# A causal attention and FFN kernel: the FFN pipeline starts one slot later, the third weight part moves one slot, and the tail has its own rows

## The edit

- `LEAD` is 7 and not 6: the gate and up products of FFN tile 0 are in slot 10 and not in slot 9, and every later FFN tile follows. There are 30 slots and not 29. Seven and not eight gate tiles share a slot with attention, and nine and not eight run alone.
- The slots in which x is quantised move by one for most tiles.
- The third weight part (`DOWN`) is quantised in slots 2 to 7 and not 1 to 6. The ten turned units go to slots 3 to 10 and not 3 to 9; units 5 and 6 both use `X_BANK`, beside the attention work, and the spare bank is no longer used.
- In the tail, the last two tiles have their sum before the norm in rows of their own (`xv`, which is free by then), and the last down product has a bank of its own. VectorE takes the norm statistics of tiles 13 and 14 after it has split the turned h of tile 15.
- The last tile's second norm: ScalarE takes the square root of the variance, VectorE the reciprocal, and VectorE subtracts the mean and multiplies in one instruction. Before, ScalarE added eps, GpSimd took the power -0.5, and ScalarE centred and scaled in two instructions.

```diff
-LEAD = 6
+LEAD = 7
-X_SLOT = (7, 8, 9, 10, 11, 11, 12, 12, 13, 13, 14, 14, 15, 15, 16, 17)
+X_SLOT = (8, 9, 10, 11, 11, 12, 12, 13, 13, 14, 14, 15, 15, 16, 16, 17)
...
-UNITS_BESIDE = {3: (0,), 4: (1,), 5: (2,), 6: (3,), 7: (4,), 8: (6,)}
-UNITS_LAST = {7: (5,), 8: (7,), 9: (8, 9)}
+UNITS_BESIDE = {3: (0,), 4: (1,), 5: (2,), 6: (3,), 7: (4,), 8: (5,), 9: (6,)}
+UNITS_LAST = {9: (7,), 10: (8, 9)}
...
-UNIT_BANK = (X_BANK,) * 5 + (SPARE_BANK, X_BANK, P_BANK, WORK_BANK, OUT_BANK)
+UNIT_BANK = (X_BANK,) * 7 + (P_BANK, WORK_BANK, OUT_BANK)
...
-DOWN_MAX_SLOT, DOWN_DIVIDE_SLOT, DOWN_SIZE_SLOT, DOWN_ADD_SLOT, DOWN_ROUND_SLOT = 1, 3, 5, 5, 6
+DOWN_MAX_SLOT, DOWN_DIVIDE_SLOT, DOWN_SIZE_SLOT, DOWN_ADD_SLOT, DOWN_ROUND_SLOT = 2, 4, 6, 6, 7
...
-            return (psC if tile == LAST - 1 else psO)[:, 0:H]
+            return (psC if tile == LAST - 1 else psO if tile < LAST else score_bank(0))[:, 0:H]
+
+        def nz_of(tile):
+
+            return nz2[:, :] if tile < LAST - 1 else xv[:, LAST - tile, :]
...
-                if EARLY < s <= LAST + LN2 + LEAD:
+                if EARLY < s < LAST + LN2 + LEAD:
                     root(s)
...
+                if m3 == LAST:
+
+                    act.wait_ge(rstd_set, roots_at(LAST + 1))
+                    act.activation(minus_root[:, :], rstd1(LAST), ACT.Copy, scale=-1.0).then_inc(sign_turned, 1)
+                    act.activation(table_probe[:, :], eps[:, :], ACT.Sqrt)
...
+                if m6 == LAST:
+                    act.wait_ge(ln2, after(LAST, 3))
+                    act.activation(deviation_of_last[:, :], mv2(LAST)[:, 1:2], ACT.Sqrt,
+                                   bias=eps[:, :]).then_inc(last_deviation_set, 1)
...
+            def last_result():
+                dve.wait_ge(last_deviation_set, 1)
+                dve.reciprocal(root_of_last[:, :], deviation_of_last[:, :]).then_inc(last_root, 1)
+                dve.wait_ge(last_root, 1)
+                dve.tensor_scalar(z1[:, :], nz_of(LAST), mv2(LAST)[:, 0:1], root_of_last[:, :],
+                                  ALU.subtract, ALU.mult).then_inc(last_row, 1)
...
-                if m6 is not None and at_end:
-                    residual2(m6)
-                    stats2(m6)
-                    moments2(m6)
+                if m5 == LAST:
+                    norm2(LAST - 2)
+                    norm2(LAST - 1)
+                if m6 == LAST:
+                    norm2(LAST)
+                    last_result()
...
-                    if m5 != LAST - 1:
-
-                        pe.wait_ge(ln2, after(m6 if m5 < LAST else m6 - 1, 3, 1))
+                    if m5 < LAST - 1:
+
+                        pe.wait_ge(ln2, after(m6, 3, 1))
```

More of the change, by code:

```diff
@@ L136, in program @@
         st1, st2 = sb("st1", [P, 6]), sb("st2", [P, 6])
+        minus_root, root_of_last, deviation_of_last = (sb(n, [P, 1]) for n in ("minus_root", "root_of_last", "deviation_of_last"))
         moments = sb("moments", [P, SLOTS, 2, 2])
@@ L222, in program @@
         h_quant, h_quant_end = sem("h_quant"), sem("h_quant_end")
+        sign_turned, last_deviation_set, last_root, last_row = sem("sign_turned"), sem("last_deviation_set"), sem("last_root"), sem("last_row")
         hT_moved = sem("hT_moved")
@@ L247, in program @@
         w_size = tuple(size.bitcast(F32) for size in w_size_r)
-        winv = sb("winv", [P, 3, DW // BLOCK])
+        winv = xq[:, X_SLOTS - 2:X_SLOTS, :].rearrange("p a n -> p (a n)")[:, 0:3 * DW // BLOCK].rearrange("p (a n) -> p a n", a=3)
         wscale = c2[:, :, :].rearrange("p a n -> p (a n)")[:, 0:3 * DW // BLOCK].rearrange("p (a n) -> p a n", a=3)
@@ L567, in store @@
             def store(tile):
-                wait(sp, x2_done, after(tile))
-                sp.dma_start(out_v[tile], x2[:, tile % 2, :]).then_inc(stored[tile % 2], 16)
+                if tile < LAST:
+                    wait(sp, x2_done, after(tile))
+                    sp.dma_start(out_v[tile], x2[:, tile % 2, :]).then_inc(stored[tile % 2], 16)
+                else:
+                    sp.wait_ge(last_row, 1)
+                    sp.dma_start(out_v[tile], z1[:, :]).then_inc(stored[tile % 2], 16)
             for s in range(SLOTS):
@@ L793, in centre2 @@
                 wait(act, x2_done, after(tile - 2))
-                act.activation(c2[:, tile % 2, :], nz2[:, :], ACT.Identity, scale=-1.0, bias=mv2(tile)[:, 0:1]).then_inc(c2_set, 1)
+                act.activation(c2[:, tile % 2, :], nz_of(tile), ACT.Identity, scale=-1.0, bias=mv2(tile)[:, 0:1]).then_inc(c2_set, 1)
             def result(tile):
@@ L893, in step_alone @@
                     gated(m3)
+                if m3 == LAST:
+                    act.wait_ge(rstd_set, roots_at(LAST + 1))
+                    act.activation(minus_root[:, :], rstd1(LAST), ACT.Copy, scale=-1.0).then_inc(sign_turned, 1)
+                    act.activation(table_probe[:, :], eps[:, :], ACT.Sqrt)
                 for m in x_at_slot(s):
                     size_of_x(m)
-                if m6 is not None and m4 != LAST:
+                if m6 is not None and m4 != LAST and m6 != LAST:
                     norm2(s)
-                if m7 is not None:
+                if m6 == LAST:
+                    act.wait_ge(ln2, after(LAST, 3))
+                    act.activation(deviation_of_last[:, :], mv2(LAST)[:, 1:2], ACT.Sqrt,
+                                   bias=eps[:, :]).then_inc(last_deviation_set, 1)
+                if m7 is not None and m7 != LAST:
                     result(m7)
@@ L1027, in residual2 @@
             def residual2(tile):
-                wait(dve, c2_set, after(tile - 1))
+                if tile < LAST - 1:
+                    wait(dve, c2_set, after(tile - 1))
                 dve.wait_ge(down_done, after(tile))
-                dve.scalar_tensor_tensor(out=nz2[:, :], in0=nx1[:, tile % N_SLOTS, :], scalar=rstd1(tile),
+                if tile == LAST:
+                    dve.wait_ge(sign_turned, 1)
+                    dve.scalar_tensor_tensor(out=nz_of(tile), in0=nx1[:, tile % N_SLOTS, :], scalar=minus_root[:, :],
+                                             in1=down_bank(tile), op0=ALU.mult, op1=ALU.subtract).then_inc(ln2, 1)
+                    return
+                dve.scalar_tensor_tensor(out=nz_of(tile), in0=nx1[:, tile % N_SLOTS, :], scalar=rstd1(tile),
                                          in1=down_bank(tile), op0=ALU.mult,
@@ L1035, in stats2 @@
                 wait(dve, ln2, after(tile, 3, 1))
-                dve.bn_stats(st2[:, :], nz2[:, :]).then_inc(ln2, 1)
+                dve.bn_stats(st2[:, :], nz_of(tile)).then_inc(ln2, 1)
             def moments2(tile):
@@ L1040, in moments2, with norm2 @@
                 dve.bn_aggr(mv2(tile), st2[:, :]).then_inc(ln2, 1)
+            def norm2(tile):
+                residual2(tile)
+                stats2(tile)
+                moments2(tile)
+            def last_result():
[4 more added lines that the diff above has]
+                                  ALU.subtract, ALU.mult).then_inc(last_row, 1)
             def residual1(tile):
@@ L1189, in step_alone @@
                 m3, m4, m5, m6 = (tile_at(s, lag) for lag in (GATE, H_QUANT, DOWN_AT, LN2))
-                at_end = m4 == LAST or m5 == LAST
+                at_end = m4 == LAST or m5 == LAST or m6 == LAST
                 if m6 is not None and not at_end:
```

## What the kernel has to compute

```python
def attn(x, Wq, bq, Wk, bk, Wv, bv, Wo, bo):          # x: 8 x 2048 x 256
    q = (x @ Wq + bq) / 16
    k, v = x @ Wk + bk, x @ Wv + bv
    scores = where(causal, q @ k.T, -inf)
    return softmax(scores) @ v @ Wo + bo

def fp4_quant_dequant(x):                              # blocks of 16 along the last axis
    scale = max(max(abs(block)) / 6, 1e-12)
    return nearest_of([0, .5, 1, 1.5, 2, 3, 4, 6], x / scale) * scale

def ffn(x, w_gate, w_up, w_down):                      # 256 -> 704 -> 256
    lin = lambda a, w: fp4_quant_dequant(a) @ fp4_quant_dequant(w).T
    return lin(silu(lin(x, w_gate)) * lin(x, w_up), w_down)

x = layernorm(x + attn(x, ...))                        # (x - mean) / sqrt(var + 1e-5)
x = layernorm(x + ffn(x, ...))
```

## Baseline

| | before |
|---|---|
| median of 3 runs | 294.08 us (292.75 to 295.28) |
| the profiled execution's own time | 293.74 us |
| its span, slowest of 8 cores | 291.9 us (cores: 287.9 to 291.9) |
| PE (TensorE matmul) busy | 272.8 us, 93% |
| DVE (VectorE) busy | 223.8 us, 77% |
| ACT (ScalarE) busy | 161.1 us, 55% |
| POOL (GpSimd) busy | 145.8 us, 50% |
| granted TensorE clock | 0.995 to 0.999 of full speed on all cores |

### One profiled run, no edit

How to read it: one execution, slowest core, us unless ns; L and a number is a source line. 1 busy time by engine, 2 the same in 40 slices (tenths; PEclk the granted TensorE clock), 3 DMA queues, 4 the chain that set the end, 5 groups by cost and what they waited for, 6 DMA issues and landing times.

```text
span 291.9 us, 5157 instructions; the slowest of 8 cores (287.9 to 291.9 us)
## 1 busy us (share of the span) xinstructions
PE 272.8 (93%) x1873; PEld 253.5 (87%) x1873; DVE 223.8 (77%) x497; ACT 161.1 (55%) x344; POOL 145.8 (50%) x154
## 2 busy tenths in 40 slices
PE   5798999999889999999999999999999999999963
PEld 3687778898878998899999989989999999999952
DVE  0268799997967867879695785875659999898893
ACT  2245464654365857394764847729354555555443
POOL 3027995236203473847469272580464744554512
PEclk9999999999999999999999999999999999999998
DMA  4790010101000000000000000000000000000001
GB/s 96 207 312 7 0 39 1 36 2 36 2 0 1 6 6 0 2 10 2 4 6 2 27 2 0 27 2 26 6 0 27 20 18 20 18 18 29 31 18 56
DMA packets 9196, 8.21 MB, mean 28 GB/s; under 512 B 1553, under 2 KB 8914, under 8 KB 9170
## 3 DMA queue, kind: packets, MB, share of 16 engines
q1 hardware_dynamic: 8352, 7.87, 8.9%
q10 hardware_dynamic: 818, 0.00, 0.2%
HBM read 5.31 MB, written 2.10 MB: 25 GB/s over the span
## 4 chain that ended last, share of the span: by engine, by line
PE 56%; DVE 27%; ACT 6%; issue 4%; DMA 3%; POOL 2%; SPq 0%; DVEq 0%; ACTq 0%; POOLq 0%
PE psS L1235 10%; PE psS L1239 9%; PE psS L1236 9%; PE psO L1235 6%; PE psO L1239 6%; PE psO L1236 6%; DMA y_in<-in_L_attn_y_all 3%; DVE chunk_max L1108 3%; DVE pT_lo L998 2%; PE psA L1379 2%; PE psA L1428 2%; ACT probs L844 2%; DVE hamax L1019 2%; DVE ffn L1063 2%; DVE z L1049 1%
## 5 line engine op out<-in xcount | busy, mean ns | idle before, releaser
L1235 PE MATMUL psO<-v_hi,pT_hi 128*128 128x256 f32 x136 | 39.6, 291 | 0.9 <-DVE pT_lo L998 0.7
L1236 PE MATMUL psO<-v_lo,pT_hi 128*128 128x256 f32 x136 | 38.5, 283 | 0.0
L1239 PE MATMUL psO<-v_hi,pT_lo 128*128 128x256 f32 x136 | 38.5, 283 | 0.0
L439 POOL TENSOR_TENSOR xq<-xq,xscale 128x256 f32<-128x256 f32 x16 | 10.2, 638 | 49.8 <-DVE xq L433 49.8
L844 ACT ACTIVATE probs<-psS,exp_bias 128x128 f32<-128x128 f32 (+15 forms) x16 | 18.7, 1168 | 27.9 <-DVE exp_bias L1120 27.9
L1235 PE MATMUL psS<-wgu_hi,xT_hi 128*128 128x352 f32 x96 | 32.1, 334 | 0.2 <-DVE xT_lo L1009 0.2
L1235 PE MATMUL psS<-yT_hi,qT_hi 128*128 128x512 f32 (+3 forms) x80 | 30.7, 383 | 1.5 <-DVE v_lo L1003 0.7
L502 POOL TENSOR_TENSOR hq<-ffn,hscale 128x704 f32<-128x704 f32 x15 | 20.9, 1390 | 21.2 <-DVE ffn L484 20.3
L1239 PE MATMUL psS<-wgu_hi,xT_lo 128*128 128x352 f32 x96 | 31.0, 323 | 0.0
L1236 PE MATMUL psS<-wgu_lo,xT_hi 128*128 128x352 f32 x96 | 31.0, 323 | 0.0
L1239 PE MATMUL psS<-yT_hi,qT_lo 128*128 128x512 f32 (+3 forms) x80 | 28.9, 361 | 0.0
(11 more groups left out here) (219 smaller groups left out, 870.2 us busy)
## 6 DMA issues: line engine op xcount, KB each, us to landing
y_in<-in_L_attn_y_all SPq DMA_DIRECT2D x8, 256.0 KB, 8.1
out<-x SPq DMA_DIRECT2D x16, 128.0 KB, 1.7
hq<-in_L_ffn_w_down SPq DMA_DIRECT2D x1, 704.0 KB, 8.9
ffn<-in_L_ffn_w_gate SPq DMA_DIRECT2D x1, 640.0 KB, 8.5
ffn<-in_L_ffn_w_up SPq DMA_DIRECT2D x1, 640.0 KB, 9.4
hT_x<-hT SPq DMA_DIRECT2D x12, 32.0 KB, 1.8
probs<-in_L_attn_Wq SPq DMA_DIRECT2D x1, 256.0 KB, 4.0
probs<-in_L_attn_Wk SPq DMA_DIRECT2D x1, 256.0 KB, 6.1
```

Of the source, the lines that this page charges most:

```text
L439: eng.tensor_tensor(blocks(xq[:, m % X_SLOTS, :]), blocks(xq[:, m % X_SLOTS, :]), spread(xscale[:, m % 2, :], H // BLOCK), ALU.mult).then_ ...
L1235: pe.matmul(dst, a_hi, b_hi, start=first, stop=False)
L1236: pe.matmul(dst, a_hi, b_lo, start=False, stop=False)
L1239: return pe.matmul(dst, a_lo, b_hi, start=False, stop=last)
```

## Measured

Slower: a run takes 2.6% more time than it did.

| | before | after |
|---|---|---|
| median | 293.73 us (292.75 to 295.28, 4 runs) | 302.07 us (299.83 to 302.78, 4 runs) |
| ratio | | 1.0259, 95% interval 1.0211 to 1.0307 |
| profiled execution's own time | 293.74 us | 302.63 us |
| spans of the cores | 287.9 to 291.9 us | 294.7 to 300.8 us |
| granted TensorE clock of the cores | 0.995 to 0.999 | 0.976 to 0.987 |

The kernel became 2.6% slower. Timed a second time beside the kernel before, as part of the experiments, it was at 299.7 against 293.38 us, a ratio of 1.0237 (1.0189 to 1.0284). The ratios are those on record for the runs, and differ a little from the quotients of the medians (1.028 for the first pair).

What follows compares the result with a forecast made beforehand. The prediction took TensorE to bound the kernel from about 100 to 268 us. It put slots 3 to 9 at zero and summed 294.08 - 0.65 - 0.1 = 293.3 us, range 290.8 to 295.8.

Steps and rivals of the forecast that it cites:

- the term for slots 3 to 9: Slots 3 to 9, where TensorE has gaps: later third weight part relieves VectorE, slot 9 keeps gaps; zero, give or take 2 us.
- 0.5 us of gaps: Slot 9: without the gate and up products that filled it, it keeps gaps like slot 8's, perhaps 0.5 us more.
- strongest way to the slower side: Slot 9 without FFN work idles TensorE 2 us or more, never absorbed: 296 us; slower by over 1% had chance 0.11.
- the moved tile to cost nothing there: FFN-only slots: moving one FFN tile there removes no matmul and TensorE is full, so no gain and no cost.
- 0.65 us for the chain of the last norm: Tail, last moments to last scaling: 1.65 us becomes an estimated 1.0 us with the new chain, 0.65 us less.
- 0.1 us in its sum: Tail: last down product could start 0.3 us earlier, but two later norms hold back the last norm; 0.1 us subtracted.

Runs made afterwards that it cites:

- run 20: Not a label of a run: the text says that TensorE "had run 20 matmuls of one column in 3.2 us", on core 7 with the filled wait.

## Afterwards

### Why the prediction was wrong

The prediction was 293.3 us, no change, with a range of 290.8 to 295.8 us. Measured were 302.07 us, and 299.7 us a second time, against 293.7 and 293.4 us before. In what follows the mark of a slot is the start of ScalarE's copy of the slot's V tile, and the length of a slot is the time from its mark to the next, on the slowest core.

**The main cause.** Moving the third weight part by one slot put its division on GpSimd into slot 4, where the last multiply of the second part already was, and ahead of it. The division waits for a reciprocal that VectorE makes only at the end of that slot. The multiply behind it was ready at about 50.7 us but ran at 56.44 us; TensorE waited 5.6 us for it in slot 5, and its granted clock was 0.50 from 58 to 64 us. With nothing but these two operations swapped in the changed kernel the time was 294.8 us, beside 293.9 us of the kernel before (ratio 1.002, 0.998 to 1.006). With nothing but the third part's slots moved in the kernel before it was 298.8 and 298.5 us. The Trainium skill, "PSUM — Partial Sum Buffer", section "Engine vs sequencer instructions", states that "ScalarE/VectorE/GpSimdE queues are strict FIFO"; the trace agrees for GpSimd, which sat idle for 7.86 us ahead of the division with a ready operation behind it.

**The step that failed** is the term for slots 3 to 9. The prediction said that a later third part relieves VectorE near 40 us by perhaps 0.5 us, and set the whole stretch at zero, give or take 2 us. The relief came in size: from the mark of slot 0 to that of slot 5 it was 22.8 us and not 23.3, also where only the third part had moved; that VectorE is its reason was not tested. But the term left out the cost in slot 5, over ten times as large. The prediction counted how much work each engine has in a slot and did not go through the order inside GpSimd's slot 4, where the diff's new number meets another operation and the `if` of the division stands first. Slot 5 took 13.8 us, against 7.2 us before and 7.3 us with the operations swapped. Filling the wait with 44 matmuls of no use kept the clock at 1.00 and brought slot 5 to 11.4 us: 2.4 us of the loss is the clock, 4.1 us is the wait itself. When the changed kernel was profiled again, slot 5 took 12.7 to 13.8 us over its cores, each with the same wait, so the clock's share lay between 1.3 and 2.4 us. The 4.1 us are less than the 5.6 us of the wait: with the operations swapped TensorE waits 0.7 us in that slot for VectorE's low part of the probabilities, and the mark of slot 6 comes about 0.6 us later behind TensorE's work than it does behind the long wait.

**Slot 9 without FFN work.** The prediction put 0.5 us of gaps there in its sum, and 2 us or more of idle time in its strongest way to the slower side. The 0.5 us came: TensorE was idle for 1.3 us of slot 9 (86.4 to 97.9 us with the operations swapped), and for 0.7 us before. The 2 us did not, and slots 6 to 8 had less idle time than before, 0.9 for 1.9 us, as the wait for the weight unit ahead of the first turned x went from slot 8 (83.90 us) to slot 9 (94.88 us). Slots 10 to 14 have 1.0 us of idle time for 0.2, so slots 6 to 14 together have 0.4 us more. The prediction's way to 296 us was not the way in which the kernel became slower.

**The FFN-only slots.** The prediction took the moved tile to cost nothing there. With the GpSimd operations swapped, the stretch from the mark of slot 15 to the end took 111.7 us (183.1 to 294.8), and in the kernel that has only the tail of the change 103.4 us: 8.3 us more. TensorE's busy time there is 6.9 us more, which is also the distance between the results of neighbouring tiles (6.8 to 6.9 us), so the other 1.4 us is idle time. From the mark of slot 0 to that of slot 15 it was 154.9 against 161.9 us, 7.0 us less, so 1.3 us net is lost. The waits of TensorE behind slot 15, for GpSimd's quantised h and for VectorE's low part of the turned x, come to 2.1 us in the one (1.6 and 0.5) and to 0.7 us in the other (0.5 and 0.2): 1.4 us more. This was read from the traces and not tested by a run. So the step that the moved tile costs nothing there was wrong as well, by 1.4 us.

**The tail.** The prediction's 0.65 us for the chain of the last norm was right in mechanism and size: 1.65 us became 0.98 us. It also said that the last down product could start 0.3 us earlier but that VectorE's two norms after the split would take most of it back, and put 0.1 us in its sum. That was too little: counted from ScalarE's second copy of the last turned h, the product starts at 0.73 us and not at 1.01, and the last sum at 3.19 us and not at 3.51, on every core of the profiles within 0.02 us. The sum starts 0.04 us behind the end of the product, and started 0.10 us behind it before, so the norms do not show as a delay. From that copy to the end of the last pass it is 5.32 us and not 6.32, a gain of 1.0 us. About 0.3 us of it is lost behind it: from the last pass to the end of the span it was 2.13 us on the slowest core before and is 2.40 us after; why was not looked into. With the tail's change alone the time was 294.11 against 293.89 us, which the spread of the runs does not tell from a gain of 0.7 us, while the trace has the stretch from slot 15 to the end 0.7 us shorter.

**The sum, as the traces have it,** from the first V tile to the end of the slowest core: 265.9 us before; 265.3 us with the tail alone, so -0.6; 266.6 us with the whole change but the two operations swapped, so +1.3 for the later FFN and third part; 272.5 us with the division first, so +5.9 (6.5 us in slot 5, of which 0.6 us comes back outside it). That is 6.6 of the 8.9 us between the profiled spans. The other 2.3 us is a later start of the slowest core. That is not a cost of the change as far as the runs show: when the kernel was timed again its slowest core started 0.5 us ahead of that of before (25.5 and 26.0 us), and the kernel with the tail alone had a core that started at 28.1 us.

### What to carry to other kernels

When work of one engine is moved to another slot, go through that engine's queue in the new slot, instruction by instruction: what stands behind the moved operation, when does the operation's own input come, and who waits for what is behind it. A busy share of 50%, as GpSimd's here, says nothing on this. Of two operations in one slot the one whose input is ready first, and whose reader comes first, belongs first: the swap cost the division nothing and brought the kernel from 302.07 and 299.7 us to 294.8 us.

A gap on a full TensorE is not all of the cost, as the matmuls behind it may run at the lower clock: with the clock kept up by matmuls of no use the same gap cost 3.7 us from the first V tile to the end, and without them 5.2 to 5.9 us.

### What the runs showed of the hardware

- The wait of 5.6 us on TensorE was followed by about 5.4 us of work at a granted clock of 0.50, with matmuls of 256 columns starting 0.21 us apart and not 0.12. With matmuls of no use in the wait, and 0.79 us of idle time left, the clock stayed at 1.00. How long the low clock lasted differed behind the same wait: on core 5 of the second profile of the changed kernel it was below 1.00 from 53 to 57 us only, on the slowest core of the first from 57 to 65 us.
- The length of a wait alone did not tell whether the clock fell. Behind waits of 2.4 us near the start (ended at 9.67 us on core 7 of the first profile of the changed kernel, at 10.82 us on core 1 with the tail alone) it stayed at 1.00. Behind one of 2.1 us (ended at 11.74 us, core 2 with the tail alone) it was 0.50 from 13 to 16 us, and behind one of 1.5 us (ended at 22.49 us, core 7 with the filled wait) 0.50 from 23 to 26 us; ahead of that one TensorE had run 20 matmuls of one column in 3.2 us. A wait of 3.0 us for an input tile, which ended at 13.50 us in the first profile of the changed kernel, was followed by a mean clock of 0.83 from 15 to 20 us.
- The start of a core moves by several us: the first V tile lay between 21.9 and 28.3 us over the cores of the profiles of before and after, and in the changed kernel four cores were 5 to 6 us later than three of the others. Three of these four had waited 3.0 to 3.7 us for an input tile and the fourth 2.4 us for a weight's load.
